# Final weighted sums of a two-layer block: two of eight token tiles handed from VectorE to ScalarE and GpSimd

## The edit

VectorE keeps the tiles 0, 1, 4, 5, 6 and 7. For tiles 2 and 3 ScalarE multiplies the two expert rows by their weights, in place, and GpSimd adds the products to `H`, one after the other. So VectorE makes 12 multiply-adds where it made 16; ScalarE has 4 new activations and GpSimd 4 new additions, each addition waiting for the one before it. The store of tiles 2-3 waits for the last addition, and ScalarE issues the store of tile 7 behind it. VectorE's order is as before, over the shorter list: the first multiply-add of the next tile comes ahead of the second of the present one, so that tile 4's first now stands ahead of tile 1's second. Loads, sizes of stores and the queues that issue them are the same.

```diff
+ADDED = [2, 3]
+SUMMED = [0, 1, 4, 5, 6, 7]
...
+        scaled = sem("scaled")
...
             for t in (0, 4):
-                sp.wait_ge(final, t + 2)
+                sp.wait_ge(final, SUMMED.index(t) + 2)
                 sp.dma_start(rows_of_two(out, t), H[:, t:t + 2, :]).then_inc(stored, 16)
-            sp.wait_ge(final, T - 1)
+            sp.wait_ge(final, SUMMED.index(T - 2) + 1)
             sp.dma_start(rows_of(out, T - 2), H[:, T - 2, :]).then_inc(stored, 16)
...
             mlp(1)
+            for i, t in enumerate(ADDED):
+                for k in range(2):
+                    n = 2 * i + k
+                    pool.wait_ge(scaled, n + 1)
+                    pool.wait_ge(res_ready, T + n)
+                    nc.gpsimd.tensor_tensor(H[:, t, :], H[:, t, :], back1[:, k, t, :], ALU.add).then_inc(res_ready, 1)
...
                 act.dma_start(back1[:, 1, t:t + 2, :], rows_of_two(y_rows[1], t, 1)).then_inc(back2[t], 16)
-            act.wait_ge(final, 4)
-            act.dma_start(rows_of_two(out, 2), H[:, 2:4, :]).then_inc(stored2, 16)
-            act.wait_ge(final, T)
+            for t in ADDED:
+                act.wait_ge(back[1][t - t % 2], 16)
+                act.wait_ge(back2[t - t % 2], 16)
+                for k in range(2):
+                    act.activation(back1[:, k, t, :], back1[:, k, t, :], ACT.Copy, scale=pmax[:, k, t:t + 1]).then_inc(scaled, 1)
+            act.wait_ge(res_ready, T + 2 * len(ADDED))
+            act.dma_start(rows_of_two(out, ADDED[0]), H[:, ADDED[0]:ADDED[0] + 2, :]).then_inc(stored2, 16)
+            act.wait_ge(final, len(SUMMED))
             act.dma_start(rows_of(out, T - 1), H[:, T - 1, :]).then_inc(stored2, 16)
...
-            summed = []
-            for t in range(T + 1):
-                if t < T:
+            summed = {}
+            for i in range(len(SUMMED) + 1):
+                if i < len(SUMMED):
+                    t = SUMMED[i]
                     dve.wait_ge(back[1][t - t % 2], 16)
-                    summed.append(did_(v.scalar_tensor_tensor(H[:, t, :], back1[:, 0, t, :], pmax[:, 0, t:t + 1], H[:, t, :],
-                                                              ALU.mult, ALU.add)))
-                if t >= 1:
-                    u = t - 1
+                    summed[t] = did_(v.scalar_tensor_tensor(H[:, t, :], back1[:, 0, t, :], pmax[:, 0, t:t + 1], H[:, t, :],
+                                                            ALU.mult, ALU.add))
+                if i >= 1:
+                    u = SUMMED[i - 1]
                     dve.wait_ge(dve_done, summed[u])
                     dve.wait_ge(back2[u - u % 2], 16)
                     v.scalar_tensor_tensor(H[:, u, :], back1[:, 1, u, :], pmax[:, 1, u:u + 1], H[:, u, :],
```

## The program it belongs to

```python
def _L1_ffn_ref(hidden_states, router_w, w1, w2):      # hidden_states: (4, 256, 192)
    ...
    topk_probs, topk_idx = jax.lax.top_k(probs, TOP_K)                 # TOP_K = 2
    ...
    balanced = topk_probs / balance
    balanced = balanced / balanced.sum(axis=-1, keepdims=True)
    h = jnp.einsum('th,eih->tei', flat, w1)
    h = jax.nn.silu(h)
    outs = jnp.einsum('tei,ehi->teh', h, w2)
    sel = jnp.take_along_axis(outs, topk_idx[:, :, None], axis=1)
    combined = (sel * balanced[..., None]).sum(axis=1)
    return combined.reshape(B, S, H)
...
h = h + _L1_ffn_ref(_layernorm(h, axis=-1), ...)
return h
```

## Baseline

| | before |
|---|---|
| median of 3 runs | 333.49 us (333.12 to 334.05) |
| profiled execution, its own time | 334.31 us |
| span of the profile | 332.3 us |
| TensorE busy | 297.2 us (89%) |
| VectorE busy | 193.5 us (58%) |
| ScalarE busy | 135.4 us (41%) |
| GpSimd busy | 138.9 us (42%) |
| loads of `y_rows` into `w2a` (`back1`) issued from | 321.60 us |
| last store issued | 330.28 us |

### One profiled run, no edit

How to read it: one execution, slowest core, us unless ns; L and a number is a source line. 1 busy time by engine, 2 the same in 40 slices (tenths; PEclk the granted TensorE clock), 3 DMA queues, 4 the chain that set the end, 5 groups by cost and what they waited for, 6 DMA issues and landing times.

```text
span 332.3 us, 9112 instructions
## 1 busy us (share of the span) xinstructions
PE 297.2 (89%) x3350; PEld 240.9 (72%) x3350; DVE 193.5 (58%) x596; ACT 135.4 (41%) x308; POOL 138.9 (42%) x160
## 2 busy tenths in 40 slices
PE   8999999988969999999969999979868999999920
PEld 3884566776459999999658877754437999999920
DVE  7972644483843444443544998775766565555516
ACT  4132222443637666667143345340023454454400
POOL 4771100050283444322232556764044666665320
PEclk9999999999999999999998999995999999999975
DMA  6845997011269766610300000000028867767127
GB/s 190 135 112 186 415 406 270 0 48 49 67 208 263 247 193 193 192 40 27 108 2 0 10 18 15 14 26 12 12 73 245 252 197 181 212 188 199 61 72 248
DMA packets 23639, 44.75 MB, mean 135 GB/s; under 512 B 4996, under 2 KB 14376, under 8 KB 23608
## 3 DMA queue, kind: packets, MB, share of 16 engines
q1 hardware_dynamic: 16472, 34.22, 32.6%
q0 software_dynamic: 4208, 7.82, 8.7%
q10 hardware_dynamic: 2928, 2.29, 2.2%
HBM read 37.53 MB, written 6.79 MB: 133 GB/s over the span
## 4 chain that ended last, share of the span: by engine, by line
PE 74%; DVE 11%; DMA 8%; issue 3%; ACT 1%; SPq 1%; DVEq 0%; POOL 0%; ACTq 0%; POOLq 0%
PE ps L689 70%; PE ps L692 4%; DMA xg<-xn_rows,gid 2%; DMA w_space<-in_w1a 2%; DMA w2a<-in_low 2%; DMA w2a<-y_rows 1%; DVE ohr L1750 1%; DMA w_space<-in_w1b 1%; DVE w_space L1495 1%; DVE w2a L1489 1%; DMA y_rows<-ys,did 1%; DVE stats L1646 1%; DVE w2b L1482 1%; DVE region L1592 0%; DVE H L1642 0%
## 5 line engine op out<-in xcount | busy, mean ns | idle before, releaser
L689 PE MATMUL ps<-xgT,w_space 64*128 64x128 f32 x1092 | 69.9, 275 | 2.7 <-DMA w_space<-in_w1a 1.6
L689 PEld LDWEIGHTS ps<-xgT,w_space 64*128 64x128 f32 x1092 | 65.5, 188 | 6.2 <-issue 3.7
L689 PE MATMUL ps<-w_space,hT 64*128 64x192 f32 x728 | 67.8, 328 | 0.1
L689 PEld LDWEIGHTS ps<-w_space,hT 64*128 64x128 f32 x728 | 59.1, 188 | 0.5 <-ACT hT L1337 0.2
L621 POOL DMA_INDIRECT y_rows<-ys,did x37 | 36.4, 984 | 55.0 <-DVE ys L1848 54.7
L612 POOL DMA_INDIRECT xg<-xn_rows,gid x38 | 36.9, 972 | 39.8 <-DVE did L1777 25.5
L689 PE MATMUL ps<-ones 128*128 128x512 bf16 x154 | 41.5, 414 | 1.2 <-DVE ones L1466 1.2
L588 POOL TENSOR_TENSOR rstd<-var_eps,mhalf 128x1 f32<-128x1 f32 (+1 forms) x28 | 16.7, 597 | 52.0 <-DVE var_eps L1580 52.0
L1831 DVE COPY xgT<-ps 128x256 f32<-128x256 f32 x38 | 16.1, 424 | 29.8 <-PE ps L692 27.7
L1350 ACT ACTIVATE w_space<-w2b 128x768 f32 x23 | 19.4, 843 | 28.0 <-PE ps L689 18.1
L689 PEld LDWEIGHTS ps<-ones 128*128 128x128 bf16 x154 | 15.6, 107 | 19.6 <-issue 7.2
(11 more groups left out here) (227 smaller groups left out, 463.6 us busy)
## 6 DMA issues: line engine op xcount, KB each, us to landing
w_space<-in_w1b SPq DMA_DIRECT2D x23, 384.0 KB
w_space<-in_w1a SPq DMA_DIRECT2D x15, 576.0 KB, 4.2
w2a<-in_w2a SPq DMA_DIRECT2D x8, 576.0 KB, 7.6
w2b<-in_w2b SPq DMA_DIRECT2D x8, 384.0 KB, 12.8
xn_rows<-xn SPq DMA_DIRECT2D x16, 96.0 KB, 1.6
region<-bn_rows ACTq DMA_DIRECT2D x2, 384.0 KB, 4.7
b2a<-in_b2a SPq DMA_DIRECT2D x1, 768.0 KB, 13.8
y_rows<-ys SPq DMA_DIRECT2D x1, 768.0 KB, 11.2
```

What stands on the lines that cost most here:

```text
L689: return nc.tensor.matmul(o, l, r, start=start, stop=stop)
```

## A guess before measuring

It took the last 11 us to be bounded mostly by the expert-row loads, at 330 to 370 GB/s until about 328.3 us. Minus 0.3 plus 0 to 0.7 gave about plus 0.1 us: 333.6 us, range 333.0 to 334.6.

## Measured

The edit cost 1.6% of the run time.

| | before | after |
|---|---|---|
| median | 333.31 us (331.04 to 334.05, 4 runs) | 338.93 us (337.69 to 341.48, 4 runs) |
| ratio | | 1.0162, 95% interval 1.0116 to 1.0209 |
| span of the profile | 332.3 us | 337.5 us |
| VectorE's first sum starts | 324.66 us | 324.67 us |
| VectorE's last sum ends | 330.24 us | 331.48 us |

The change makes the kernel slower by 5.6 us. The two profiled executions agree to 0.01 us at the first sum, so the 5.2 us between their spans arise behind it, in two parts: the last store goes out 1.2 us later, and the program ends 4.0 us later after that store than it did.

A forecast was written before the change was run, and what follows sets the result against it.

The forecast's parts named there:

- the worst way: GpSimd slow beside a busy VectorE, 1.0 us per addition, ending at 330.9: kernel 334.8 us; slower by over 0.3% had chance 0.18.
- its own delays: With GpSimd slow, the store of tiles 2-3 and tile 7's behind it leave 0.7 to 1.1 us later than before.
- the bunched stores: At the end, 576 KB of stores bunched instead of 384 KB; at 280 GB/s the extra 192 KB cost up to 0.7 us.
- minus 0.3 us for VectorE's sums: VectorE's last sum ends at 329.9 to 330.0 us instead of 330.24, a gain of about 0.3 us, not 1.3.
- nine sums at 0.33 us behind the wait for tile 4: VectorE stands still from 325.7 to 327.0 us before tile 4's first sum, then nine sums end at 329.9 to 330.0.
- The gain is lost to the loads: Four fewer sums save 1.3 us at most; most is lost as tiles 4-5 land at about 327.0 us, 6-7 at 328.1.

## Looking back

### Why the prediction was wrong

It forecast no change, 333.6 us within 333.0 to 334.6, with 334.8 us for the worst way; measured are 338.93 us. (The 334.8 do not follow from its own delays: 0.7 to 1.1 us on top of 333.49 are 334.2 to 334.6, unless part of the bunched stores' cost is added.)

**The main cause was not in the sum at all: the drain that closes GpSimd's program.** The prediction's sum was minus 0.3 us for VectorE's sums plus 0 to 0.7 us for the bunched stores. It had no term for what GpSimd does behind its last addition, and so put it at nothing. But GpSimd's closing DRAIN, an instruction at the end of each engine's program, ends 7.7 us after GpSimd's last instruction. In the kernel before that instruction is the last scatter, at 320.2 us, and the drain is over at 327.9, 4.4 us before the program closes, so it costs nothing. The change gives GpSimd work until 329.63 us, the drain ends at 337.3, and the program at 337.5, though the DMA engines are still after about 333 us. The profile before had it to read: 7.7 us on top of 329.4, where the additions were forecast to end, are 337.1. A fill of 0.1 us put on GpSimd behind the last sum of the kernel before, and nothing else, took it from 333.47 to 340.14 us; with the same fill placed 4.4 us earlier, the time from VectorE's first sum to the end was 4.5 us shorter (336.49 us for the whole kernel). With a drain written out behind the last scatter of the changed kernel, where it hides beside the loads, the closing one took 0.68 us instead of 8.30 and the kernel 335.87 us instead of 338.93. Without the drain the changed kernel would have ended about 2.0 us after its last store, as before, at 333.5 us; by this estimate the drain accounts for 4.0 us of the 5.2 between the spans. The kernel with the drain written out gives back only 3.1 us, as its additions have to wait for that drain until 327.76 us instead of starting at 326.85, and its load of tiles 4-5 came late too.

**The second miss: the pace of VectorE beside GpSimd.** The prediction had nine sums at 0.33 us behind the wait for tile 4, and looked for the danger on GpSimd's side, as additions of 1.0 us instead of 0.6. It was the other way round. The additions took 0.59 us each, and VectorE's sums were spaced 0.73 us, so that the last sum ended at 331.48 us instead of the 329.9 to 330.0 forecast. Before it ended at 330.24; this is the 1.2 us by which the last store is later. With the additions left out, and ScalarE's products and the loads still there, all sums took 0.41 to 0.42 us and the kernel 333.62 us. The Trainium skill, page "SBUF — State Buffer", section "Who interferes with whom", says that a VectorE instruction with two SBUF inputs contends with a GpSimd instruction that reads SBUF, and that ScalarE waits on no one. The traces agree with both: each sum reads two SBUF tensors and took 0.81 us beside an addition, 0.41 us beside a product; and ScalarE's four products took 1.49 us together, with GpSimd's additions beside them and without.

**What held.** The gain is lost to the loads: VectorE stood still before tile 4's first sum until 327.05 us, where 327.0 was forecast. The kernel before starts that sum at 327.20, with the same nine sums left from it on. ScalarE's products began at 326.31 (forecast 326.2), GpSimd's additions ran from 326.85 to 329.63 (forecast 326.6 to 329.4). That VectorE does not end 1.3 us sooner was right; even the 0.3 us that were forecast did not come, as with the additions gone its sums still took the 5.6 us of before. The prediction followed the moved work itself rightly and missed what that work did to its neighbour and to the end of its own engine's program. The bunching of the stores, put at 0 to 0.7 us, shows in no more than 0.1: from the last store's issue to ScalarE's closing instruction it is 333.4 - 331.5 = 1.9 us, and was 332.1 - 330.3 = 1.8. With the drain written out, where the store of tiles 2-3 leaves 1.2 us before the last one instead of 1.9, it was 2.2.

### What to carry to other kernels

The end of a program is the last of all engines' closing instructions, not the last store. Before late work is given to an idle engine, look at what that engine does after its present last instruction: here GpSimd, which had issued indirect DMAs, needed 7.7 us to close, so anything it did later than about 8 us before the end lengthened the program, one for one, unless a drain was put earlier in its stream. No kernel here was without indirect DMAs, so that they are the reason is not shown; read the end of the closing DRAIN in your own profile. And when the moved work runs beside a VectorE operation with two SBUF tensors, price VectorE at its pace beside GpSimd (0.73 us here, not 0.33), even if GpSimd keeps its own.

### What the runs showed of the hardware that was not expected

- GpSimd's first drain behind its scatters ended 7.7 us after the instruction ahead of it in all six kernels profiled, whether that instruction was the last scatter itself or came 6 to 11 us behind it; a second drain in the same program ended 0.1 us after its last instruction. So it is not the landing of the scatters that it waits for: their rows were read back from 322 us on. What it does in that time, and whether it needs indirect DMAs or grows with their number, stays open.
- The Trainium skill, page "VectorE: DVE Perf Modes", section "The DRAIN you can't avoid", tells of DRAINs of about 12 ns on all five engines, from the runtime's preamble and postamble. Of the DRAINs that close this program, which carry a line of the kernel, SyncE's 13 ns and ScalarE's 8 ns are of that size; VectorE's 664, TensorE's 1828 and GpSimd's 8300 are not, and for them the measurement decides. VectorE's and TensorE's end within 0.1 us of their engine's last instruction, so only GpSimd's holds up the end.
- Beside GpSimd's additions VectorE's sums fall into their step: sums start at 327.57, 328.31 and 329.04 us and additions at 327.58, 328.31 and 329.04. Each addition took 0.59 us, also the first one, which began while VectorE stood still; it is the sum that went from 0.41 to 0.81 us. With the drain written out the first addition started in the middle of a sum and took 0.65 us, the other three 0.59.
